# Graph attention layer: the comparison that makes the one-hots takes its row numbers from PSUM

## Chip, cores and metric

The kernel runs on one core of one Trainium2 chip. The metric is device microseconds of one execution, as the median of several runs. Before the change three runs gave 2052.02, 2054.02 and 2054.72 us; the median is 2054.02.

## What is computed

A graph attention layer over 12500 nodes with 128 features and 200000 edges in the order of their target node, with 8 heads of 16 features. Cut to what matters:

```
h = layer_norm(x);  xl = h @ Wl.T + bl;  xr = h @ Wr.T + br;  e = edge_attr @ We.T
z = leaky_relu(xl[src] + xr[dst] + e)              # per edge
logits = sum over each head of z * att
alpha = softmax of logits over the edges of one dst
x1 = x + segment_sum(xl[src] * alpha, dst) + bias
x2 = x1 + relu(layer_norm(x1) @ fc.T) @ proj.T
out = layer_norm(x + x2)
```

Matrices and sums are in float32.

## The kernel before

A first stage computes `xl` for all nodes and stores it in DRAM as `xl_tab`. The main stage works through 112 items. An item is 1792 edges, held as 14 chunks of 128 (an edge is a partition, a chunk a column), together with a window of 128 nodes that starts at the item's base. For each item a one-hot tile `m16` in bf16, of 128 edges x 128 nodes x 14 chunks, says which node of the window each edge goes to. It is used in three ways: as it stands, for the maxima of a node (L689); copied to f32 (`m32`, L977) as the stationary side of the message sums (`sums`, L639); and turned by PE (`flip`, L633) and copied by ACT (`one_hots`, L946) into `mt`, with which the rows of `xr` are spread to the edges (L625) and maxima are sent back (L730).

The loop is a software pipeline with a depth of five, written out by hand: in step w each engine executes a fixed list of instructions that belong to item w (flag `p`), w-1 (`a`), w-2 (`b`), w-3 (`c`) and w-4 (`d`). Nothing reorders these lists; an engine that waits holds up everything behind it in its list. Semaphores count items, so `done(w, k)` means "of item w-k".

POOL issues 14 gathers an item, one for each chunk (L529), that bring the rows of `xl_tab` named by `src` into `gx`. Four items fit in `gx`, so a gather of item w waits until DVE has made the messages of item w-4 (`v_msg`). SP loads an item's indices (`edg`, `drow`; `load_edges`, L364), its edge features and node rows.

What the change touches, in the order of a step:

- ACT converts the edges' target nodes to row numbers in the window, `dl` = `edg` minus the base, as 128 x 14 in bf16 (L957). It stands behind the second relu of z.
- PE computes z group by group (four groups, `z_start` and `z_end`), transposes the window's node rows (L676) and the scan (L679), and then makes the 28 products of the message sums into the bank `pag` (L639). Then come the maxima's candidates (L689), the product for `xr` of the window (L694), the first half of the flip (L633), the third group of z, the carry product from item to item (L708), the fourth group of z, the projection (L719, also into `pag`) and the second half of the flip.
- DVE compares `dl`, broadcast over the nodes, with the constant `node_no` and so makes `m16` (L1254, `v_m`). Next in its list it adds PE's message sums to the running sums (L1259, waits `pe_agg`), then four short instructions up to the reciprocal (L1271), the rest of item w-3's attention up to its statistics (L1292), and `xv`, the window's `xr` (L1296). Then it adds the gathered rows to the third group of z (L1193, `add_xl`), and after ACT's relu of that group (L921) goes on with it; it subtracts from `xv` (L1311) the bf16 copy of it that ACT makes (L982). ACT makes that copy behind the first half of `one_hots` (L946).
- The carry product waits for `xv`, as its result and the product that `xv` is made from lie in one PSUM bank, `pcy`.

A step on DVE ends with the reduction of the second half of the logits (L1212, 128x48); the next step's first transpose on PE (L666) waits for it.

Of the kernel before, what the change touches and what calls it, by code (L numbers as in the profile page):

```python
# [26 lines left out]
P = 128  # L27
N, E, D, H = 12500, 200000, 128, 8
HC = D // H
CH = 14  # L30
# [38 lines left out]
def gnn_kernel(nc, x, ea_t, edges, dst_row, bounds, ln1_w, wlr_t, blr, we_t, att, attn_bias,  # L69
# [3 lines left out]
    with ExitStack() as ctx:  # L73
# [64 lines left out]
        xres = sb("xres", [P, D])  # L138
        dl = sb("dl", [P, 2, CW], BF16)
        runf = sb("runf", [P, 2, P])  # L140
# [59 lines left out]
        mlp_end = pz[:, 1, 0]  # L200
        carry, aggr, mlp_out = pcy[:, 0:AW + H + 1], pag[:, 0:AW], pag[:, 256:256 + D]

        tab_a, tab_b, tab_at = pdx[:, 0:WT], pdx[:, WT:2 * WT], pdx[:, 2 * WT:2 * WT + 1]
# [47 lines left out]

        pe_csum = sem("pe_csum")
        pe_xt = sem("pe_xt"); pe_xm = sem("pe_xm")
# [92 lines left out]
        def _(sp):  # L346
# [17 lines left out]
            def load_edges(w, j):  # L364

                g = sp.value_load(item_i[0:1, 0, bass.ds(w, 1)], min_val=0, max_val=G - 1)
                sp.dma_start(edg[:, j], edges[:, bass.ds(g, 1)].rearrange("p a k c -> p (a k) c")).then_inc(idx_loaded[j], 16)
                sp.dma_start(drow[0:CH * H, j, :], dst_row[bass.ds(g, 1)].rearrange("a c e -> (a c) e")).then_inc(idx_loaded[j], 16)

            def load_xq(w, j):  # L370
# [90 lines left out]
        def _(pool):  # L461
# [56 lines left out]
            def gathers(w, j, r, groups=GROUPS):  # L518
                pool.wait_ge(idx_loaded[j], in_slot(r, j, 0, UN, 32))
                if not (isinstance(w, int) and w < UN):  # L520
# [28 lines left out]
        def _(pe):  # L549
# [98 lines left out]
            def step(w, j, r, lo, hi):  # L648
# [31 lines left out]
                if c:  # L680
                    pe.wait_ge(v_msg, done(w, 3))
                    pe.wait_ge(a_den, done(w, 3))
                    pe.wait_ge(a_m32, done(w, 3))
                    sums((j - 3) % UN, CH if b else LAST)
# [7 lines left out]
                if p:  # L692
                    pe.wait_ge(a_xt, done(w, 0))
                    pe.matmul(xm_ps, xqt[:], w_lr[:, D:2 * D], start=True, stop=True).then_inc(pe_xm, 1)  # L694
                    pe.wait_ge(v_m, done(w, 0))
                    if not (isinstance(w, int) and w < 1):
                        pe.wait_ge(a_mt, done(w, 1, 2, 2))
                    flip(j, 0)
                if a:
                    z_start(w, j, r, 2, groups)  # L700
                    z_end(w, j, 2, groups)
                if b:
# [3 lines left out]
                    if p:  # L706
                        pe.wait_ge(v_xv, done(w, 0))
                    pe.matmul(carry, sel[:, u], accs[:, u], start=True, stop=True).then_inc(pe_carry, 1)  # L708
                if a and p:
                    z_start(w, j, r, 3, groups)  # L710
                    z_end(w, j, 3, groups)
                if d:
                    pe.wait_ge(a_hid, done(w, 4))
                    if c:
                        pe.wait_ge(v_acc, done(w, 3))
                    else:
                        pe.wait_ge(v_y, done(w, 5))
# [137 lines left out]
        def _(act):  # L855

            nc.scalar.preload_act_table_set("natural_log_exp_and_others")
            act.wait_ge(eps_made, 1)

# [3 lines left out]
            def xl_step(b, t, s, lo, hi):  # L863
# [24 lines left out]
                if b == ALL_BATCHES - 4:  # L888
                    act.wait_ge(tables, 1)
                    act.wait_ge(idx_loaded[0], 32)  # L890
                    nc.scalar.activation(dl[:, 0], edg[:, 0, 1], ACT.Identity, bias=minus_base[:, 0:1]).then_inc(a_dl, 1)
# [45 lines left out]
            def step(w, j, r, lo, hi):  # L937
# [10 lines left out]
                if a:  # L948
                    relu(w, 0, groups)
                if d:  # L950
                    act.wait_ge(pe_fc, done(w, 4))
                    nc.scalar.activation(hid[:].rearrange("p a n -> p (a n)"), pnd[:], ACT.Relu).then_inc(a_hid, 1)
                if a:
                    relu(w, 1, groups)
                if p:
                    act.wait_ge(idx_loaded[j], in_slot(r, j, 0, UN, 32))
                    nc.scalar.activation(dl[:, n], edg[:, j, 1], ACT.Identity, bias=minus_base[:, bass.ds(w, 1)]).then_inc(a_dl, 1)  # L957
                if p:
# [131 lines left out]
        def _(dve):  # L1090
            V = nc.vector

            V.memset(eps_t[:], EPS).then_inc(eps_made, 1)

            def groups_of_items():
# [15 lines left out]
            def xl_step(b, t, s, lo, hi):  # L1111
# [60 lines left out]
                if b == ALL_BATCHES - 2:  # L1172
                    dve.wait_ge(idx_loaded[0], 32)
                    V.tensor_tensor(vs[:, 0, :, H], edg[:, 0, 1, 0:CH], edg[:, 0, 2, 0:CH], ALU.not_equal).then_inc(v_last, 1)
# [40 lines left out]
            def step(w, j, r, lo, hi):  # L1215
# [34 lines left out]
                if a:  # L1250
                    times_att(w, 1, groups)
                if p:
                    dve.wait_ge(a_dl, done(w, 0))
                    V.tensor_tensor(m16[:, j], dl[:, n].unsqueeze(1).broadcast_to([P, P, CW]), node_no[:],  # L1254
                                    ALU.is_equal).then_inc(v_m, 1)
                if c:
# [3 lines left out]
                if p:  # L1260
                    dve.wait_ge(idx_loaded[j], in_slot(r, j, 0, UN, 32))
                    V.tensor_tensor(vs[:, j, :, H], edg[:, j, 1, 0:CH], edg[:, j, 2, 0:CH], ALU.not_equal).then_inc(v_last, 1)
# [3 lines left out]
                if p:  # L1266
                    V.tensor_tensor(runf[0:CH * H, n, 1:P], drow[0:CH * H, j, 0:P - 1], drow[0:CH * H, j, 1:P],
                                    ALU.subtract).then_inc(v_diff, 1)
                if c:
                    dve.wait_ge(v_den, done(w, 3))  # L1270
# [336 lines left out]
```

## Time and profile before

| what | value |
|---|---|
| median of three runs | 2054.02 us |
| the profiled execution | 2050.17 us |
| its span (first to last instruction) | 2048.4 us |
| instructions | 64659 |
| granted TensorE clock, mean over the span | 0.995 |
| PE, DVE busy | 1895.7 us, 1896.8 us |
| ACT, POOL busy | 1545.3 us, 1501.2 us |

Busy time is the union of an engine's instructions. An instruction on DVE or ACT that waits for nothing starts a little before the end of the one ahead of it. In a row of the timeline the idle time of the engine just before the instruction, and what ended it, stand in brackets. POOL's time between two gathers, in which its queue issues the next one, is told as a wait for "issue".

### The profile page before, as it was taken

Reading aid. Unit: us, or ns where it says so; the run is one execution under the profiler, and the core shown is the slowest. Engines: PE = TensorE matmul, PEld = TensorE weight load, DVE = VectorE, ACT = ScalarE, POOL = GpSimd, SP = SyncE. Lnnn points to the kernel's source line nnn. Section 1 sums busy time; section 2 is a strip of 40 time slices with the busy share of each in tenths; the row PEclk is TensorE's granted clock in tenths of the full one; section 3 lists DMA queues with packets and bytes.
Section 4 is the critical chain, followed back from the end, with each engine's and each line's share of the span. In section 5 each row is a group of like instructions: output and inputs, shape, how many; then the busy total and the mean of one; then the engine's idle time right before and its main releaser. Section 6 shows DMA issues by size and latency. Waiting matters only on the chain.

```text
span 2048.4 us, 64659 instructions
## 1 busy us (share of the span) xinstructions
PE 1895.7 (93%) x20500; PEld 1815.9 (89%) x20500; DVE 1896.8 (93%) x5722; ACT 1545.3 (75%) x3813; POOL 1501.2 (73%) x1594
## 2 busy tenths in 40 slices
PE   7799999999999999999999999999999999999998
PEld 6689998988988999989889889889988999899887
DVE  8799999999999999999999999999999999999997
ACT  5577777777777777777777777777777777777776
POOL 5577777777777777777777777777777777777772
PEclk9999999999999999999999999999999999999999
DMA  8444444443434344334444444444433344443430
GB/s 246 152 121 123 121 121 122 122 122 121 121 122 121 122 122 121 112 116 121 122 122 122 122 121 122 121 122 122 122 116 113 120 122 122 122 122 121 122 118 25
DMA packets 155978, 250.66 MB, mean 122 GB/s; under 512 B 51696, under 2 KB 116336, under 8 KB 155936
## 3 DMA queue, kind: packets, MB, share of 16 engines
q1 hardware_dynamic: 105920, 147.62, 23.6%
q0 software_dynamic: 50016, 102.53, 17.1%
q8 instruction: 20, 0.33, 0.1%
q14 instruction: 22, 0.18, 0.0%
HBM read 236.18 MB, written 13.83 MB: 122 GB/s over the span
## 4 chain that ended last, share of the span: by engine, by line
POOL 67%; issue 24%; DVE 4%; PE 3%; ACT 1%; DMA 1%; SPq 0%; POOLq 0%; DVEq 0%; ACTq 0%
POOL gx L529 67%; PE pz L616 1%; DVE pf L1122 0%; DVE pst L1145 0%; DMA px<-x_in 0%; DVE lg L1212 0%; PE pz L625 0%; PE pag L790 0%; DVE zl L1206 0%; PE pag L639 0%; PE pz L618 0%; DVE pmv L1134 0%; DVE zl L1199 0%; DVE pz L1193 0%; PE pz L747 0%
## 5 line engine op out<-in xcount | busy, mean ns | idle before, releaser
L529 POOL DMA_INDIRECT gx<-xl_tab,edg x1549 | 1471.6, 950 | 488.2 <-issue 471.7
L616 PE MATMUL pz<-w_e,ea 128*128 128x128 f32 x3126 | 557.0, 283 | 28.5 <-DMA gx<-xl_tab,edg 25.8
L616 PEld LDWEIGHTS pz<-w_e,ea 128*128 128x128 f32 x3126 | 440.7, 192 | 47.4 <-issue 47.1
L977 ACT ACTIVATE m<-m 128x1792 f32<-128x1792 bf16 x111 | 396.5, 3572 | 0.0
L921 ACT ACTIVATE zr<-pz 128x512 f32<-128x512 f32 (+1 forms) x447 | 241.4, 540 | 190.6 <-DVE pz L1193 106.1
L639 PE MATMUL pag<-msg,m 128*128 128x136 f32 x3052 | 372.8, 279 | 0.0
L639 PEld LDWEIGHTS pag<-msg,m 128*128 128x128 f32 x3052 | 361.3, 190 | 0.0
L618 PE MATMUL pz<-gx,ident 128*128 128x128 f32 x1792 | 347.2, 275 | 0.0
L625 PE MATMUL pz<-xrw,mt 128*128 128x128 bf16 x4689 | 336.4, 220 | 0.0
L1199 DVE SCALAR_TENSOR_TENSOR zl<-pz,zr 128x512 f32<-128x512 f32 (+1 forms) x447 | 274.6, 614 | 55.5 <-ACT zr L921 55.5
L625 PEld LDWEIGHTS pz<-xrw,mt 128*128 128x128 bf16 x4689 | 301.9, 98 | 5.5
L1206 DVE TENSOR_TENSOR zl<-zl,pdx 128x512 f32<-128x512 f32 (+1 forms) x447 | 275.3, 616 | 3.9
L618 PEld LDWEIGHTS pz<-gx,ident 128*128 128x128 f32 x1792 | 272.7, 192 | 0.0
L1212 DVE TENSOR_REDUCE lg<-zl 128x64 f32<-128x1024 f32 x224 | 241.4, 1078 | 3.8
L1373 DVE TENSOR_TENSOR msg<-gx,pdx 128x1792 f32<-128x1792 f32 x110 | 221.1, 2010 | 0.0
L946 ACT ACTIVATE mt<-pmt 128x1024 bf16<-128x1024 bf16 x222 | 202.2, 911 | 0.0
L1193 DVE TENSOR_TENSOR pz<-pz,gx 128x256 f32<-128x256 f32 x223 | 125.2, 562 | 28.3 <-PE pz L625 15.4
L633 PE MATMUL pmt<-ident,m 128*128 128x128 bf16 x1568 | 131.8, 224 | 3.4 <-ACT mt L904 1.7
L633 PEld LDWEIGHTS pmt<-ident,m 128*128 128x128 bf16 x1568 | 124.8, 144 | 4.1 <-DVE m L1254 2.0
L1254 DVE TENSOR_TENSOR m<-dl,node_no 128x1792 bf16<-128x1792 bf16 x111 | 120.5, 1086 | 0.0
L661 PE MATMUL pnd<-hnt,w_fc 128*128 128x128 f32 x864 | 119.9, 282 | 0.0
L719 PE MATMUL pag<-w_pr,hid 128*128 128x128 f32 x864 | 119.9, 282 | 0.0
(257 smaller groups left out, 3052.4 us busy)
## 6 DMA issues: line engine op xcount, KB each, us to landing
ea<-ea_t_in SPq DMA_DIRECT2D x112, 896.0 KB
gx<-xl_tab,edg POOLq DMA_INDIRECT x1549
xq<-x_in SPq DMA_DIRECT2D x112, 64.0 KB
xw<-x_in SPq DMA_DIRECT2D x112, 64.0 KB
out_rows<-ob SPq DMA_DIRECT2D x112, 64.0 KB
px<-x_in SPq DMA_DIRECT2D x33, 192.0 KB, 3.6
xl_tab<-pf SPq DMA_DIRECT2D x33, 192.0 KB, 3.0
drow<-dst_row_in SPq DMA_DIRECT2D x112, 56.0 KB
```

The source lines that it names most:

```text
L529: pool.indirect_dma_start(out=gx[:, j, c, :], out_offset=None, in_=rows, in_offset=bass.IndirectOffsetOnAxis(ap=edg[:, j, 0, c:c + 1], axi ...
L616: pe.matmul(pz[:, q % 2, k], ea[:, (j - 1) % 2, (c0 + k) * P:(c0 + k + 1) * P], w_e[:], start=k == 0, stop=False)
L618: pe.matmul(pz[:, q % 2, k], ident[:], gx[:, (j - 1) % UN, c0 + k], start=False, stop=False)
L625: ins = pe.matmul(pz[:, q % 2, k], mt[:, (j - 1) % UN, (c0 + k) * P:(c0 + k + 1) * P], xrw[:, (j - 1) % 2, part], start=False, stop=k == n ...
L633: ins = pe.transpose(pmt[:, k * P:(k + 1) * P], m16[:, j, :, c0 + k], ident16[:])
L639: ins = pe.matmul(aggr, m32[:, s, k], msg[:, k * H:(k + 1) * H].rearrange("p a b -> p (a b)"), start=k == 0, stop=k == n - 1)
L921: nc.scalar.activation(zr[:, c0:c0 + n], pz[:, q % 2, 0:n], ACT.Relu).then_inc(a_relu, 1)
L977: nc.scalar.activation(m32[:, (j - 1) % UN], m16[:, (j - 1) % UN].rearrange("p n c -> p c n")[:, 0:CH], ACT.Copy).then_inc(a_m32, 1)
L1199: V.scalar_tensor_tensor(zl[:, c0:c0 + n], pz[:, q % 2, 0:n], SLOPE / (1.0 - SLOPE), zr[:, c0:c0 + n], ALU.mult, ALU.add).then_inc(v_leak, 1)
L1206: V.tensor_tensor(zl[:, c0:c0 + n], zl[:, c0:c0 + n], att_ps.unsqueeze(1).broadcast_to([P, n, D]), ALU.mult).then_inc(v_att, 1)
L1212: V.tensor_reduce(lg[:, (j - 1) % 2, c0 * H:(c0 + n) * H], zl[:, c0:c0 + n].rearrange("p c (h k) -> p (c h) k", k=HC), AX.X, ALU.add).then ...
L1373: V.tensor_tensor(msg[:, 0:m * H, 0:HC], gx[:, (j - 2) % UN, 0:m].rearrange("p c (h k) -> p (c h) k", k=HC), exp_ps[:, 0:m * H].unsqueeze( ...
```

## The change

The row numbers take another way. SP loads, with the item's other indices, the target nodes a second time as 14 rows of 128 (`dst_i`). ACT subtracts the base and writes the first 14 partitions of a 128 x 128 bf16 tile (`dst16`; its other rows are zeroed once at the start); this instruction stands behind the first relu of z. PE transposes that tile into the bank `pag` (`dl_ps`, beside the message sums' columns), ahead of the message sums. DVE's comparison reads `dl_ps` from PSUM and `node_no` from SBUF. It moves in DVE's list to a place behind the running sums and three further instructions, ahead of the reciprocal. PE's first half of the flip moves behind the carry product, and the projection waits for the comparison. The first item's comparison, made before the loop, stays as it was. Waits on the index loads count three transfers, not two.

```diff
-        dl = sb("dl", [P, 2, CW], BF16)
+        dl = sb("dl", [P, 1, CW], BF16)
+        dst_i = sb("dst_i", [CH, UN, P], I32)
+        dst16 = sb("dst16", [P, 2, P], BF16)
...
+        dl_ps = pag[:, 160:160 + P // 2].bitcast(BF16)
...
+                sp.dma_start(dst_i[:, j, :], dst_row[bass.ds(g, 1)].rearrange("a (c h) e -> (a c) h e", h=H)[:, 0]).then_inc(idx_loaded[j], 16)
... PE
                 if c:
                     pe.wait_ge(v_msg, done(w, 3))
+                if p:
+                    pe.wait_ge(a_dl, done(w, 0))
+                    pe.transpose(dl_ps, dst16[:, j % 2], ident16[:]).then_inc(pe_dl, 1)
+                if c:
                     pe.wait_ge(a_den, done(w, 3))
                     pe.wait_ge(a_m32, done(w, 3))
                     sums((j - 3) % UN, CH if b else LAST)
...
                     pe.matmul(xm_ps, xqt[:], w_lr[:, D:2 * D], start=True, stop=True).then_inc(pe_xm, 1)
-                    pe.wait_ge(v_m, done(w, 0))
-                    if not (isinstance(w, int) and w < 1):
-                        pe.wait_ge(a_mt, done(w, 1, 2, 2))
-                    flip(j, 0)
...
                     pe.matmul(carry, sel[:, u], accs[:, u], start=True, stop=True).then_inc(pe_carry, 1)
+                if p:
+                    pe.wait_ge(v_m, done(w, 0))
+                    if not (isinstance(w, int) and w < 1):
+                        pe.wait_ge(a_mt, done(w, 1, 2, 2))
+                    flip(j, 0)
...
                     pe.wait_ge(a_hid, done(w, 4))
-                    if c:
+                    if p:
+                        pe.wait_ge(v_m, done(w, 0))
+                    elif c:
                         pe.wait_ge(v_acc, done(w, 3))
... ACT
                     relu(w, 0, groups)
+                if p:
+                    act.wait_ge(idx_loaded[j], in_slot(r, j, 0, UN, 48))
+                    nc.scalar.activation(dst16[0:CH, n], dst_i[:, j], ACT.Identity, bias=minus_base[0:CH, bass.ds(w, 1)]).then_inc(a_dl, 1)
...
                     relu(w, 1, groups)
-                if p:
-                    act.wait_ge(idx_loaded[j], in_slot(r, j, 0, UN, 32))
-                    nc.scalar.activation(dl[:, n], edg[:, j, 1], ACT.Identity, bias=minus_base[:, bass.ds(w, 1)]).then_inc(a_dl, 1)
... DVE
             V.memset(eps_t[:], EPS).then_inc(eps_made, 1)
+            V.memset(dst16[:], 0.0).then_inc(eps_made, 1)
...
                     times_att(w, 1, groups)
-                if p:
-                    dve.wait_ge(a_dl, done(w, 0))
-                    V.tensor_tensor(m16[:, j], dl[:, n].unsqueeze(1).broadcast_to([P, P, CW]), node_no[:],
-                                    ALU.is_equal).then_inc(v_m, 1)
...
                     V.tensor_tensor(runf[0:CH * H, n, 1:P], drow[0:CH * H, j, 0:P - 1], drow[0:CH * H, j, 1:P],
                                     ALU.subtract).then_inc(v_diff, 1)
+                    dve.wait_ge(pe_dl, done(w, 1))
+                    V.tensor_tensor(m16[:, j], dl_ps[:, 0:CW].unsqueeze(1).broadcast_to([P, P, CW]), node_no[:],
+                                    ALU.is_equal).then_inc(v_m, 1)
```

## Rows read from the trace of the kernel before

**Rows 1.** The page: engines (us, share, instructions), last chain, and the gather's group.

```profile
PE 1895.7 (93%) x20500; PEld 1815.9 (89%) x20500; DVE 1896.8 (93%) x5722; ACT 1545.3 (75%) x3813; POOL 1501.2 (73%) x1594
...
POOL 67%; issue 24%; DVE 4%; PE 3%; ACT 1%; DMA 1%; SPq 0%; POOLq 0%; DVEq 0%; ACTq 0%
...
L529 POOL DMA_INDIRECT gx<-xl_tab,edg x1549 | 1471.6, 950 | 488.2 <-issue 471.7
```

**Rows 2.** Line L529: ns min/median/max, first and last start; who waited (us, times).

```profile
L529 POOL DMA_INDIRECT gx<-xl_tab,edg x1549: 940/944/1617, 67.3 to 2009.7; - x194
...
  PE pz L616: 25.8, 98
```

**Rows 3.** Groups of 500 to 1500 us: busy us, mean ns; idle before, releaser.

```profile
L529 POOL DMA_INDIRECT gx<-xl_tab,edg x800 | 756.5, 946 | 243.8 <-issue 243.8
```

**Rows 4.** Timeline of DVE (start us, length us), the reduction that ends a step.

```profile
89.39 0.95 DVE L1212 TENSOR_REDUCE lg<-zl 128x48 f32<-128x768 f32 x1
...
191.68 0.95 DVE L1212 TENSOR_REDUCE lg<-zl 128x48 f32<-128x768 f32 x1
...
208.79 0.95 DVE L1212 TENSOR_REDUCE lg<-zl 128x48 f32<-128x768 f32 x1
...
2009.48 0.95 DVE L1212 TENSOR_REDUCE lg<-zl 128x48 f32<-128x768 f32 x1
```

**Rows 5.** Timeline of DVE within the step that begins at 191.68 us.

```profile
192.82 2.01 DVE L1373 TENSOR_TENSOR msg<-gx,pdx 128x1792 f32<-128x1792 f32 x1
...
198.27 1.09 DVE L1254 TENSOR_TENSOR m<-dl,node_no 128x1792 bf16<-128x1792 bf16 x1
199.28 0.30 DVE L1259 TENSOR_TENSOR accs<-tmpa,pag 128x136 f32<-128x136 f32 x1
...
199.89 0.20 DVE L1271 RECIPROCAL rden<-rden 128x8 f32<-128x8 f32 x1
...
201.11 0.33 DVE L1296 SCALAR_TENSOR_TENSOR xv<-pcy,xq_rs,b_lr 128x128 f32<-128x128 f32 x1
201.52 0.43 DVE L1193 TENSOR_TENSOR pz<-pz,gx 128x256 f32<-128x256 f32 x1
...
203.51 0.29 DVE L1311 TENSOR_TENSOR xres<-xv,xrw 128x128 f32<-128x128 f32 x1 [0.29 <-ACT xrw L982]
```

**Rows 6.** Timeline of PE in the same step.

```profile
192.69 0.32 PE L666 MATMUL pch<-ident,lg 128*112 128x128 f32 x1 [0.41 <-DVE lg L1212]
...
195.41 0.28 PE L676 MATMUL pcy<-ident,xq 128*128 128x128 f32 x1
195.53 0.26 PE L679 MATMUL pch<-ident,scan 112*128 112x112 f32 x1
195.63 3.42 PE L639 MATMUL pag<-msg,m 128*128 128x136 f32 x28
...
200.00 0.65 PE L633 MATMUL pmt<-ident,m 128*128 128x128 bf16 x8
...
201.59 0.48 PE L708 MATMUL pcy<-accs,sel 128*128 128x145 f32 x2
201.91 1.05 PE L616 MATMUL pz<-w_e,ea 128*128 128x128 f32 x8
```

**Rows 7.** Timeline of ACT in the same step.

```profile
195.61 0.60 ACT L921 ACTIVATE zr<-pz 128x512 f32<-128x512 f32 x1 [0.29 <-PE pz L625]
...
201.99 0.39 ACT L921 ACTIVATE zr<-pz 128x256 f32<-128x256 f32 x1 [0.68 <-DVE pz L1193]
202.27 1.02 ACT L946 ACTIVATE mt<-pmt 128x1024 bf16<-128x1024 bf16 x1
203.17 0.31 ACT L982 ACTIVATE xrw<-xv 128x128 bf16<-128x128 f32 x1
```

**Rows 8.** Waits of SP's queue: us in total, times, longest us.

```profile
SPq L340 <- PE pz L625: 566.3, 110, 8.4
```

**Rows 9.** Timeline of POOL in the same step.

```profile
198.56 1.61 POOL L529 DMA_INDIRECT gx<-xl_tab,edg  x1 [0.30 <-issue]
```

More of the change, by code:

```diff
@@ L250, in gnn_kernel @@
         pe_fc = sem("pe_fc"); pe_agg = sem("pe_agg"); pe_proj = sem("pe_proj")
-        pe_csum = sem("pe_csum")
+        pe_csum = sem("pe_csum"); pe_dl = sem("pe_dl")
         pe_xt = sem("pe_xt"); pe_xm = sem("pe_xm")
@@ L518, in gathers @@
             def gathers(w, j, r, groups=GROUPS):
-                pool.wait_ge(idx_loaded[j], in_slot(r, j, 0, UN, 32))
+                pool.wait_ge(idx_loaded[j], in_slot(r, j, 0, UN, 48))
                 if not (isinstance(w, int) and w < UN):
@@ L857, in _ @@
             nc.scalar.preload_act_table_set("natural_log_exp_and_others")
-            act.wait_ge(eps_made, 1)
+            act.wait_ge(eps_made, 2)
             act.wait_ge(lr_loaded, 16 * 2)
@@ L889, in xl_step @@
                     act.wait_ge(tables, 1)
-                    act.wait_ge(idx_loaded[0], 32)
+                    act.wait_ge(idx_loaded[0], 48)
                     nc.scalar.activation(dl[:, 0], edg[:, 0, 1], ACT.Identity, bias=minus_base[:, 0:1]).then_inc(a_dl, 1)
@@ L1172, in xl_step @@
                 if b == ALL_BATCHES - 2:
-                    dve.wait_ge(idx_loaded[0], 32)
+                    dve.wait_ge(idx_loaded[0], 48)
                     V.tensor_tensor(vs[:, 0, :, H], edg[:, 0, 1, 0:CH], edg[:, 0, 2, 0:CH], ALU.not_equal).then_inc(v_last, 1)
@@ L1260, in step @@
                 if p:
-                    dve.wait_ge(idx_loaded[j], in_slot(r, j, 0, UN, 32))
+                    dve.wait_ge(idx_loaded[j], in_slot(r, j, 0, UN, 48))
                     V.tensor_tensor(vs[:, j, :, H], edg[:, j, 1, 0:CH], edg[:, j, 2, 0:CH], ALU.not_equal).then_inc(v_last, 1)
```

## The prediction

> **What bounds the kernel now.** I read the page's engine shares and chain first [rows 1]. PE and DVE are both at 93%, yet the chain that ended last is 67% POOL and 24% "issue": the bound by that view is neither of the two busy engines but the stream of row gathers, whose 944 ns are followed by 0.3 us in which the queue only issues the next. The gather's own line [rows 2] and the groups of the middle 1000 us [rows 3] confirm it: 800 gathers in 1000 us, busy 756.5 and 243.8 of issue, so POOL does nothing else and waits for nobody. That is 1000/800 = 1.25 us each and 14 x 1.25 = 17.50 us an item. PE waits for gathers 98 times, 25.8 us in all [rows 2].
>
> Next, how near are the other engines to that pace? One DVE instruction ends every step, the second reduction of the logits [rows 4]. From 191.68 to 208.79 the step took 17.11 us, and PE's rows of that step tell no wait for a gather: early on POOL still has a lead. So the loop of PE, ACT and DVE alone needs 17.11, and POOL's 17.50 covers it by only 0.39 us an item. Over the whole run the 110 intervals from 89.39 to 2009.48 sum to 1920.09 us.
>
> Then the order of time in that step. DVE [rows 5] runs the comparison (L1254) from 198.27 for 1.09 us; the next instruction, the running sums at L1259, starts at 199.28, 1.01 later. It needs PE's 28 sums (L639), which run from 195.63 for 3.42, to 199.05 [rows 6]. So the comparison fills just the time in which DVE would otherwise wait for PE. PE cannot be earlier: its run starts with the transpose at 192.69 that waits for the logits of 191.68, and it is then gapless up to the sums.
>
> **The change part by part**, walked through this step, in its times.
>
> *Dropped from its place.* Behind L1206, which ends where the comparison began, DVE reaches the running sums at 198.27 but PE has them at 199.05 plus the new transpose. The two single transposes ahead of the sums start 0.12 and 0.10 after one another; I take 0.10 for the new one (its bounds: 0, and 0.28, the whole length of one) [rows 6]. 199.15 and 0.03 to be released (as L1311 starts 0.03 after the end of the ACT copy that it waits for, [rows 5, 7]) make 199.18: DVE idles 0.91 us where before it compared.
>
> *Put back four instructions later.* From the running sums to the reciprocal (L1271) there were 199.89 - 199.28 = 0.61 us of DVE work [rows 5], which now stands ahead of the comparison: it begins at 199.79. Its length with one operand in PSUM is not in the trace. Bounds: 1.09 as it is, and 2.01, the same 128x1792 elements in f32 with one PSUM operand (L1373) [rows 5]; below 1.09 I see no reason, since the element count and types stay. I take 1.09, the row with the same types, whose pitch is 1.01. The reciprocal then starts at 200.80, 0.91 late, and the chain up to xv (L1296) with it: 202.02 for 0.33, to 202.35. The addition at L1193 followed xv's end by 0.08, since PE was only just ready [rows 5]. PE now is not late there (the flip no longer stands ahead of this group), and DVE instructions that do not wait overlap by about 0.08: 202.27, 0.75 late.
>
> *The flip behind the carry product.* The carry product (L708) started 0.15 us after xv's end [rows 5, 6]; it waits for xv because both use one bank. It moves to 202.50, and what is queued behind it on PE is now the first flip (L633) as well: 201.91 - 201.59 = 0.32 for the product's pair, so flips from 202.82, 0.65 long, to 203.47 [rows 6]. ACT's copy of the flipped half (L946) followed its relu at 202.27 [rows 7]; the relu, 0.75 later, would allow 203.02, but the flip allows only 203.50. The copy of xv (L982) follows by 203.17 - 202.27 = 0.90: 204.40 for 0.31, to 204.71. DVE's subtraction at L1311 waits for exactly that copy (0.29 idle before it already now), so it starts at 204.74 instead of 203.51: 1.23 late.
>
> *The rest of the step.* From L1311 to the next step's mark DVE takes 208.79 - 203.51 = 5.28 us [rows 4, 5]. I find no wait in it that the shift makes worse, since PE's and ACT's work that it needs moves by the same 1.2 us. The next mark is at 210.02 and the step is 18.34 us.
>
> *Edits at no cost.* ACT's conversion of the row numbers goes ahead of the hidden layer's relu. It takes about the 0.3 us of the one it replaces, and ACT waits 0.29 for PE before the next relu [rows 7]; without that cover it would cost 0.2. The third index transfer adds 7 KB an item on SP's queue. That queue sleeps 566.3 us on old items' PE work [rows 8] and loads indices about two steps ahead; if the transfer were late, POOL would wait for it, and at 18.34 POOL has 0.84 us an item in hand. The memset at the start lies beside the first loads. The projection's new wait for the comparison is met long before, as the flip ahead of it on PE waited for the same.
>
> *POOL's side.* The gather that began at 198.56, while the comparison read two SBUF operands, took 1.61 instead of 0.944 us [rows 9]. All of this contention is small: mean 950 against a median of 944 over 1549 gathers [rows 1, 2], 1549 x 0.006 = 9.3 us. The Trainium skill (SBUF — State Buffer, Who interferes with whom) says that a DVE instruction with two SBUF inputs contends with a GpSimd instruction that reads SBUF; by that rule, and the trace agrees, the new form frees these gathers. But with a step of 18.34 POOL, at 17.50, is no longer what the step waits for, and the 9.3 us lie off the path.
>
> *The sum.* Of the 110 intervals, 109 hold running sums (the first does not): 109 x 18.34 + 17.11 = 2016.2 against 1920.09, +96.1 us. The profiled execution took 2050.17 us (span 2048.4), 3.85 below the median of 2054.02. So 2050.17 + 96.1 = 2146.3, and as a median 2150.1, forecast as 2150 us, 4.7% slower.
>
> Bounds of the walk. If the flip's place cost nothing (PE or ACT catching up 0.48), the step is 17.86: +43.8, 2097.8. If the transpose costs its whole 0.28, the step is 18.52: +115.7, 2169.7. If a wait for gathers stayed besides (25.8/98 = 0.26 a time), 18.78: 2198.1.
>
> **Rivals.** *The comparison loses its rate.* In favour: the only 128x1792 row with a PSUM operand takes 2.01 us [rows 5]; against: its elements are f32. Then the comparison lengthens by 0.92, all of it on the path between the running sums and xv: 18.34 + 0.92 = 19.26, 109 x 19.26 + 17.11 = 2116.5, +196.4, median 2250.4. The Trainium skill (VectorE: DVE Perf Modes, The perf-mode tier table) lists tensor_tensor at 1x with any PSUM operand, which would be this rival; its Vector Engine (DVE) Microarchitecture Reference (5.1 Performance modes) lists conditions of 2x_1P that ask for 16-bit types and unit steps and not for SBUF, which would be my 1.09. No row here decides between them.
>
> *POOL stays the bound and loses its contention: faster.* If what the new order adds to the engines' loop stays under the 0.39 us that POOL covers, the item still takes 14 gathers, and these shed up to 9.3 us: 2050.17 - 9.3 = 2040.9, median 2044.7, 0.45% faster. For it: the 1.61 us gather beside the comparison [rows 9]. Against it: PE would have to deliver the sums at least half a microsecond earlier, and it has no gap to take that from [rows 6]. A loop that just touches 17.5 gives no change.
>
> **How the numbers follow.** The walk as taken, with its bounds 2097.8 to 2198.1: 0.82. The slower comparison: 0.12. POOL still the bound: 0.06, of which 0.05 is faster and 0.01 no change (within 0.2%, about what a measurement of this kernel can tell). So slower 0.94. The range takes the first case's bounds, 2095 to 2200, and leaves out little more than the rivals' 0.18.
>
> **What would show it.** Right: L1259 idles about 0.9 us each item, released by PE's sums; the comparison's row still has 1.09 us; PE idles about 1 us ahead of L708, on DVE; L1311 waits about 0.8 on ACT's copy; the mark's pitch is 18.3; POOL waits for DVE's messages instead of issuing without end, and gathers over 1.3 us vanish. Wrong: a pitch of 17.4 to 17.5 with POOL still gapless; a comparison near 2 us; or L1311's wait at its old 0.3, which would say that the flip's new place is free.

## The result and the profile after

The changed kernel takes 2189.09 us as the median of four runs (2188.06 to 2189.41), against 2054.14 us for the kernel before (2052.02 to 2054.72). The ratio is 1.0661, with a 95% interval of 1.0649 to 1.0674: 6.6% slower. The forecast was 2150 us with a range of 2095 to 2200. So the side and the range held, and some 39 us are missing from the sum.

The page of the changed kernel first: engines (us, share, instructions), the granted TensorE clock in tenths over 40 slices, the DMA queues that carry instructions (packets, MB, share), the chain that ended last, and the gather's group.

```profile
PE 1964.0 (90%) x20611; PEld 1897.8 (87%) x20611; DVE 1883.2 (86%) x5723; ACT 1570.8 (72%) x3813; POOL 1492.0 (68%) x1594
...
PEclk9899999999999999999999999999999999999999
...
q8 instruction: 20, 0.33, 0.1%
q14 instruction: 23, 0.19, 0.0%
...
PE 57%; DVE 32%; issue 4%; ACT 4%; DMA 1%; SPq 1%; DVEq 0%; ACTq 0%
...
L533 POOL DMA_INDIRECT gx<-xl_tab,edg x1549 | 1462.4, 944 | 614.2 <-issue 490.3
```

In [rows 1] the chain was 67% POOL; now POOL is not in it, and PE and DVE hand the time to each other. DVE and POOL have 14 and 9 us less busy time than before and PE has 68 us more; no busy share tells why the span grew by 138.7 us (2187.1 against 2048.4). The order of time within one step tells it.

Timeline of DVE in the changed kernel, in the step that begins at 202.22 us (start, length, then the idle time before it and what ended it). The lines answer to [rows 5]: the running sums are now L1267, the comparison L1278, `xv` L1307, the addition to the third group L1205, the subtraction L1322; L1224 is the mark of [rows 4].

```profile
202.22 0.95 DVE L1224 TENSOR_REDUCE lg<-zl 128x48 f32<-128x768 f32 x1
...
208.23 0.68 DVE L1218 TENSOR_TENSOR zl<-zl,pdx 128x512 f32<-128x512 f32 x1
209.73 0.30 DVE L1267 TENSOR_TENSOR accs<-tmpa,pag 128x136 f32<-128x136 f32 x1 [0.83 <-PE pag L643]
...
210.35 1.08 DVE L1278 TENSOR_TENSOR m<-pag,node_no 128x1792 bf16<-128x1792 bf16 x1
211.35 0.19 DVE L1282 RECIPROCAL rden<-rden 128x8 f32<-128x8 f32 x1
...
212.55 0.33 DVE L1307 SCALAR_TENSOR_TENSOR xv<-pcy,xq_rs,b_lr 128x128 f32<-128x128 f32 x1
212.80 0.42 DVE L1205 TENSOR_TENSOR pz<-pz,gx 128x256 f32<-128x256 f32 x1
...
215.28 0.29 DVE L1322 TENSOR_TENSOR xres<-xv,xrw 128x128 f32<-128x128 f32 x1 [0.79 <-ACT xrw L993]
...
220.61 0.95 DVE L1224 TENSOR_REDUCE lg<-zl 128x48 f32<-128x768 f32 x1
```

Where the comparison stood, DVE now idles for 0.83 us until PE's sums are there. The comparison takes 1.08 us with its operand in PSUM, and the subtraction waits 0.79 us for ACT's copy. The same step on PE (the lines answer to [rows 6]; L688 is the new transpose, L712 the carry product, L637 the flip):

```profile
206.08 0.26 PE L683 MATMUL pch<-ident,scan 112*128 112x112 f32 x1
206.18 0.22 PE L688 MATMUL pag<-ident,dst 128*128 128x128 bf16 x1
206.24 3.46 PE L643 MATMUL pag<-msg,m 128*128 128x136 f32 x28
...
211.09 0.50 PE L629 MATMUL pz<-xrw,mt 128*128 128x128 bf16 x6
213.03 0.49 PE L712 MATMUL pcy<-accs,sel 128*128 128x145 f32 x2 [1.44 <-DVE xv L1307]
213.35 0.64 PE L637 MATMUL pmt<-ident,m 128*128 128x128 bf16 x8
```

The sums follow the new transpose by 0.06 us. PE idles 1.44 us ahead of the carry product, on `xv`, and the flip is queued behind it. In the kernel before, the last products of the third group (L629 here, L625 there) stood almost next to the carry product, which began at 201.59 [rows 6]:

```profile
200.98 0.50 PE L625 MATMUL pz<-xrw,mt 128*128 128x128 bf16 x6
```

PE ended them 9.80 us behind the mark then and 9.37 now, 0.43 earlier, as the flip no longer stands ahead of them. With the 0.11 us between them and the carry product before, and the 0.90 by which that product starts later, this makes the 1.44.

This step takes 18.39 us. But the steps are not alike. Busy time by step in the changed kernel, each stretch from mark to mark (us; busy time and instructions of PE, PEld, DVE, ACT, POOL; the mean granted clock; DMA share; GB/s):

```profile
220.61:239.04 18.43, 16.78 (x187) 16.22 (x186) 16.28 (x49) 13.69 (x33) 13.86 (x16) 1.00 0.42 121
239.04:257.38 18.34, 16.32 (x182) 15.76 (x182) 16.20 (x49) 13.68 (x33) 14.06 (x15) 1.00 0.40 113
257.38:276.64 19.26, 17.32 (x178) 16.62 (x178) 16.26 (x48) 13.76 (x33) 14.40 (x16) 0.91 0.38 104
276.64:294.99 18.35, 16.81 (x189) 16.38 (x187) 16.20 (x49) 13.65 (x33) 14.07 (x15) 1.00 0.44 132
294.99:314.17 19.18, 17.35 (x180) 16.79 (x179) 16.30 (x48) 13.68 (x33) 14.32 (x16) 0.91 0.37 104
```

From 257 us on nearly every second step is long. The long ones here have a mean clock of 0.91, the short ones 1.00. Of the 110 steps 62 have a mean of 18.35 us and 48 a mean of 19.16. PE's timeline where the clock falls, against the same instructions one step of full clock earlier (both of the changed kernel):

```profile
231.41 0.48 PE L712 MATMUL pcy<-accs,sel 128*128 128x145 f32 x2 [1.42 <-DVE xv L1307]
231.73 0.64 PE L637 MATMUL pmt<-ident,m 128*128 128x128 bf16 x8
232.21 1.11 PE L620 MATMUL pz<-w_e,ea 128*128 128x128 f32 x8
...
268.34 0.82 PE L712 MATMUL pcy<-accs,sel 128*128 128x145 f32 x2 [1.44 <-DVE xv L1307]
268.95 1.06 PE L637 MATMUL pmt<-ident,m 128*128 128x128 bf16 x8
269.81 1.96 PE L620 MATMUL pz<-w_e,ea 128*128 128x128 f32 x8
```

The granted clock goes to its lower level (1.2 GHz) at 268.16 us, near the end of PE's idle 1.44 us, and stays there for 3.41 us. The carry product, the flip and the fourth group of z take nearly twice as long, and the flip is what ACT and then DVE wait for. In the kernel before the clock stays at its upper level (2.4 GHz) from 99.3 to 2017.6 us.

### The profile page after: what moved, and what is told of

It reads as the page before. It is cut to its first block, busy times and chain, and to the rows that moved or that the text cites. A ratio compares the mean times of both kernels' runs of the same rounds, so it can differ in the third digit from the quotient of the medians.

```text
span 2187.1 us, 65137 instructions
## 1 busy us (share of the span) xinstructions
PE 1964.0 (90%) x20611; PEld 1897.8 (87%) x20611; DVE 1883.2 (86%) x5723; ACT 1570.8 (72%) x3813; POOL 1492.0 (68%) x1594
## 3 DMA queue, kind: packets, MB, share of 16 engines
q0 software_dynamic: 50016, 102.53, 17.5%
## 4 chain that ended last, share of the span: by engine, by line
PE 57%; DVE 32%; issue 4%; ACT 4%; DMA 1%; SPq 1%; DVEq 0%; ACTq 0%
PE pag L643 17%; PE pz L620 11%; PE pz L629 7%; PE pz L622 7%; DVE lg L1224 6%; DVE m L1278 5%; PE pmt L637 4%; DVE zl L1218 3%; ACT mt L957 3%; PE pcy L712 3%; PE pag L730 2%; PE pnd L665 2%; DVE zl L1211 2%; DVE xv L1307 2%; DVE attn L1288 1%
## 5 line engine op out<-in xcount | busy, mean ns | idle before, releaser
L620 PE MATMUL pz<-w_e,ea 128*128 128x128 f32 x3126 | 600.8, 302 | 1.4 <-issue 0.4
L620 PEld LDWEIGHTS pz<-w_e,ea 128*128 128x128 f32 x3126 | 480.9, 210 | 7.3 <-issue 2.8
L629 PE MATMUL pz<-xrw,mt 128*128 128x128 bf16 x4689 | 346.4, 223 | 0.5 <-ACT mt L957 0.5
L629 PEld LDWEIGHTS pz<-xrw,mt 128*128 128x128 bf16 x4689 | 314.2, 101 | 8.4 <-ACT mt L957 0.6
L957 ACT ACTIVATE mt<-pmt 128x1024 bf16<-128x1024 bf16 x222 | 203.1, 915 | 69.5 <-PE pmt L637 69.5
L1224 DVE TENSOR_REDUCE lg<-zl 128x64 f32<-128x1024 f32 x224 | 241.0, 1076 | 3.8
L712 PE MATMUL pcy<-accs,sel 128*128 128x145 f32 x220 | 62.4, 371 | 156.9 <-DVE xv L1307 156.9
L712 PEld LDWEIGHTS pcy<-accs,sel 128*128 128x128 f32 x220 | 36.9, 210 | 172.7 <-issue 172.7
L637 PE MATMUL pmt<-ident,m 128*128 128x128 bf16 x1568 | 151.4, 246 | 2.6 <-DVE m L1278 1.3
L637 PEld LDWEIGHTS pmt<-ident,m 128*128 128x128 bf16 x1568 | 141.7, 149 | 5.7 <-DVE m L1278 1.5
L1322 DVE TENSOR_TENSOR xres<-xv,xrw 128x128 f32<-128x128 f32 x111 | 32.4, 292 | 114.6 <-ACT xrw L993 114.6
L1205 DVE TENSOR_TENSOR pz<-pz,gx 128x256 f32<-128x256 f32 x223 | 123.6, 554 | 6.9 <-PE pz L629 6.6
```

Of the source, the lines that this page charges most:

```text
L620: pe.matmul(pz[:, q % 2, k], ea[:, (j - 1) % 2, (c0 + k) * P:(c0 + k + 1) * P], w_e[:], start=k == 0, stop=False)
L629: ins = pe.matmul(pz[:, q % 2, k], mt[:, (j - 1) % UN, (c0 + k) * P:(c0 + k + 1) * P], xrw[:, (j - 1) % 2, part], start=False, stop=k == n ...
L637: ins = pe.transpose(pmt[:, k * P:(k + 1) * P], m16[:, j, :, c0 + k], ident16[:])
L957: nc.scalar.activation(mt[:, j, c0 * P:(c0 + m) * P], pmt[:, 0:m * P], ACT.Copy).then_inc(a_mt, 1)
L1224: V.tensor_reduce(lg[:, (j - 1) % 2, c0 * H:(c0 + n) * H], zl[:, c0:c0 + n].rearrange("p c (h k) -> p (c h) k", k=HC), AX.X, ALU.add).then ...
```

## The experiments

Two theories stood at first. Theory O: the order alone makes the new step (the comparison behind the running sums, the flip behind the carry product), and the missing 39 us are PE's clock. Against it: the operand in PSUM, or the way to it, costs something of its own.

### The flip ahead of the carry product

The changed kernel with the first flip one place earlier, so that it doesn't wait for `xv`:

```diff
                     z_end(w, j, 2, groups)
+                if p:
+                    ... the flip and its two waits
                 if b:
                     ... carry product, waits for xv
-                if p:
-                    ... the flip and its two waits
```

> The changed kernel with one edit: the first half of the flip stands ahead of the carry product instead of behind it. Theory O (the order costs: DVE idles for PE's sums, the carry product waits for xv, the flip queued behind it holds up ACT's copy and L1322; PE's idle 1.44 us also lowers its clock in every second step): L1322's wait falls from 0.79 to about 0.3, PE's gap from 1.44 to about 0.9, the undisturbed step from 18.36 to about 17.87; near 2100 us if the clock then stays up, near 2140 if it still falls in every second step. Theory P (the new path costs: PSUM operand, transpose, third index transfer): nothing moves, 2189.

Measured: 2097.55 us (2095.91 to 2099.81), ratio to before 1.0213 (1.0198 to 1.0229). The steps have a mean of 17.88 us, none is over 18.1, and the clock stays at its upper level from 102.0 to 2064.6 us. Waits of this kernel (us in total, times, longest):

```profile
PE pcy L717 <- DVE xv L1307: 92.7, 109, 0.9
DVE accs L1267 <- PE pag L643: 90.8, 109, 0.9
...
DVE xres L1322 <- ACT xrw L993: 33.0, 111, 0.7
```

DVE's wait for the sums is the changed kernel's 90.8 us to the digit; the wait at L1322 is back at 33.0 us (114.6 in the changed kernel), and PE's idle time ahead of the carry product is 92.7 / 109 = 0.85 us instead of 1.44. So the flip's place is worth 91.5 us of the 135: 109 x 0.48 = 52 as the prediction had priced it (its lower bound was 2097.8), and about 39 from the clock, which no longer falls.

### Five products in PE's gap

The changed kernel with five products of the identity with itself ahead of the carry product, to fill the gap:

```diff
                         pe.wait_ge(a_sel, done(w, 3))
+                    if p and d:
+                        pe.wait_ge(a_hid, done(w, 4))
+                        for k in range(5):
+                            pe.matmul(pnd[:, 0:P], ident[:], ident[:], start=True, stop=True)
                     if p:
                         pe.wait_ge(v_xv, done(w, 0))
```

> The changed kernel with five products of the identity that nobody reads, put on PE in the time in which it waits for xv (about 1.1 of the 1.44 us idle). Theory O: the clock stays at its upper level, every step takes 18.36 instead of 18.36 and 19.15 in turn; 109 x 0.36 = 39 us less than 2189, near 2150. If the clock's fall only goes along with the delay and costs nothing, the time stays at 2189 or grows by what the products delay.

Measured: 2242.99, 2257.99, 2280.17 and 2280.72 us in four runs, a miss for both theories. In the trace, of the run of 2257.99, 97 steps have a mean of 18.30 us and none of them is over 18.7; but 13 have a mean of 27.1. PE at the start of one of them, and the instruction queues of the page:

```profile
q8 instruction: 138, 2.26, 0.5%
...
q14 instruction: 23, 0.19, 0.0%
```

```profile
276.95 0.79 PE L620 MATMUL pz<-w_e,ea 128*128 128x128 f32 x2 [7.24 <-issue]
277.53 0.63 PE L622 MATMUL pz<-gx,ident 128*128 128x128 f32 x2
```

PE waits 7.24 us for no engine, and the queue that brings PE's instructions has 138 packets instead of 20. The Trainium skill (Runtime: NRT & Kernel Launch, Instruction fetch mechanics) says that a taken branch whose target isn't in the engine's window of instructions makes it fetch them by DMA before it goes on; the trace agrees, as two of these packets come at 272.5 us, within PE's idle time, and the 7.24 us are the price here. In the changed kernel no packet of this queue comes between 270 and 2156 us; here they go on coming in each round of the loop that has a long step, and in the stretches without one they stop. The five products had made the loop longer. The granted clock falls in the long steps too, so their 27.1 us are not the wait alone. The whole time thus tells little of the filler, but one stretch does: in the 35 steps from 1332 to 1973 us no packet comes, the gap is filled, the clock stays at its upper level, and the steps have a mean of 18.30 us, as theory O wants. Why only 13 rounds of the loop show the wait isn't settled.

### The order alone

The kernel before with nothing but the two moves; the comparison keeps its operand in SBUF:

```diff
-                    flip(j, 0)          # ahead of the third group of z
...
                     pe.matmul(carry, ...)
+                    flip(j, 0)          # behind the carry product
...
-                    V.tensor_tensor(m16[:, j], dl[:, n]..., node_no[:], ALU.is_equal)   # ahead of the running sums
...
+                    V.tensor_tensor(m16[:, j], dl[:, n]..., node_no[:], ALU.is_equal)   # ahead of the reciprocal
```

> The kernel before with the order of the changed one alone: the comparison stands behind the running sums and three further instructions, the flip behind the carry product; the row numbers come from SBUF as before, with no transpose and no third transfer. Theory O: steps of 18.29 (18.36 less 0.07 for the transpose), and 19.1 wherever the clock falls: 2140 to 2182 us. Theory P: 2054, as before.

Measured: 2149.37 us (2147.73 to 2149.94), ratio 1.0469 (1.0453 to 1.0485). 94 steps have a mean of 18.24 us, and 16 steps, with a fallen clock, 19.07. So most of the loss is there without a PSUM operand: 4.7% of the 6.6%. The clock's price in this kernel is 16 x 0.83 = 13 us; in the changed kernel 48 x 0.81 = 39. The difference of 39.7 us between the two kernels is thus 26 us of clock and 110 x 0.11 = 12 us of a longer undisturbed step, of which the transpose explains 0.06 an item and the rest is open. What makes the clock fall in 48 steps of the one and in 16 of the other isn't settled: PE's gaps ahead of the carry product are as long in both, 157.5 us in 109 here and 156.9 in the changed kernel.

This kernel also shows what the PSUM operand is good for. The gather's own line (ns min/median/max, first and last start), in this kernel, whose one-hot comparison reads two SBUF operands, and then in the changed one:

```profile
L529 POOL DMA_INDIRECT gx<-xl_tab,edg x1549: 939/947/1622, 67.6 to 2084.5; - x194
```

```profile
L533 POOL DMA_INDIRECT gx<-xl_tab,edg x1549: 938/944/1059, 72.4 to 2126.4; - x194
```

The long gathers are gone: the mean is 983.9 ns here and 944.1 in the changed kernel, 1549 x 0.0398 = 62 us of POOL's time. By their times in the traces every gather over 1.3 us, 73 here and 8 in the kernel before, overlaps a comparison. The 219 that overlap one have a mean of 1139.6 ns here, and 217 such in the changed kernel 943.9, so the comparison accounts for some 43 of the 62 us. But in neither does anyone wait for a gather, so these 62 us are worth nothing.

### The operand alone, at the old place

The kernel before with the transposed row numbers as operand, but with comparison and flip at their old places. The row numbers lie in the bank `pnd`, where the hidden layer's result must have been read first:

```diff
+        dl_ps = pnd[:, 0:P // 2].bitcast(BF16)
...
+                    pe.wait_ge(a_dl, done(w, 0))
+                    if d:
+                        pe.wait_ge(a_hid, done(w, 4))
+                    pe.transpose(dl_ps, dst16[:, j % 2], ident16[:]).then_inc(pe_dl, 1)
                     ... message sums
...
-                    dve.wait_ge(a_dl, done(w, 0))
-                    V.tensor_tensor(m16[:, j], dl[:, n]..., node_no[:], ALU.is_equal)
+                    dve.wait_ge(pe_dl, done(w, 1))
+                    V.tensor_tensor(m16[:, j], dl_ps[:, 0:CW]..., node_no[:], ALU.is_equal)
```

> The changed kernel with the order of the kernel before: row numbers through the transpose and a PSUM operand, but the transpose writes the bank pnd (free between the hidden layer's relu and the next transpose), so that the comparison and the flip can stand at their old places. Theory O: the comparison keeps 1.08 us, the engines' loop stays near 17.1 and POOL bounds at 14 x 1.247 = 17.46 without gathers over 1.1 us: 2045 to 2050, up to 9 us under 2054. Theory P: at least 2150; a part of the loss remains.

Measured: 2059.75 us (2056.78 to 2060.57), ratio 1.0031 (1.0021 to 1.0042): a miss, slower than before instead of a little faster. PE's timeline in the step that begins at 196.75 us:

```profile
200.60 0.26 PE L683 MATMUL pch<-ident,scan 112*128 112x112 f32 x1
200.82 0.22 PE L690 MATMUL pnd<-ident,dst 128*128 128x128 bf16 x1
200.94 1.28 PE L643 MATMUL pag<-msg,m 128*128 128x136 f32 x9
```

The sums begin 4.19 us behind the mark; in [rows 4, 6] it was 195.63 - 191.68 = 3.95. Those 0.24 us are two thirds of the 0.39 that POOL covered. The steps have a mean of 17.51 us from the start, and nobody waits for a gather, so the loop of PE, ACT and DVE now needs 17.5 by itself; what adds the rest is not traced. The next two kernels ask whether the loss lies with the place of the transpose and its wait, or with the operand.

### The operand alone, without a new wait on PE

The same, with the row numbers in free columns of the bank `pcy` and the transpose just ahead of the window's, so that PE doesn't wait for the hidden layer ahead of the sums. DVE's comparison waits for ACT's copy of the window as well, and PE's product for the window's `xr`, which writes the same bank, for the comparison:

```diff
-        dl_ps = pnd[:, 0:P // 2].bitcast(BF16)
+        dl_ps = pcy[:, 160:160 + P // 2].bitcast(BF16)
...
+                    pe.wait_ge(a_dl, done(w, 0))
+                    pe.transpose(dl_ps, dst16[:, j % 2], ident16[:]).then_inc(pe_dl, 1)
                     pe.transpose(xt_ps, xq[:, j % 2], ident[:]).then_inc(pe_xt, 1)
...
                     dve.wait_ge(pe_dl, done(w, 1))
+                    dve.wait_ge(a_xt, done(w, 0))
                     V.tensor_tensor(m16[:, j], dl_ps[:, 0:CW]..., node_no[:], ALU.is_equal)
```

> The kernel before with the comparison's row numbers from PSUM, everything at its old place in the lists; other than in the run with the old place before, the transposed row numbers lie in free columns of the bank of the carry (pcy), so that no wait for the hidden layer stands ahead of the message sums, and the transpose follows the window's transpose without a wait of its own. Theory A (what the earlier run with the old order lost was its wait for the hidden layer and the late transpose, not the operand): PE's sums start only about 0.06 us later than before, the loop of PE, ACT and DVE needs about 17.2 us, POOL bounds again at 14 x 1.25 = 17.50 or a little less (gathers at 947), and the time is 2045 to 2055. Theory B (the path through PSUM itself costs what that run lost): 2059 or more, with steps of 17.5 to 17.6 and no wait of PE for gathers. The first gather of the rows of xl starts at about 71 us as in the other kernels with the third index transfer, if that transfer is what delays the start.

Measured: 2164.65 us (2161.59 to 2167.66), ratio 1.0561 (1.0547 to 1.0575), another miss of both. Three steps of four are what theory A wants (84 steps, mean 17.24 us); 25 have a mean of 22.6, and the first took 19.3. DVE in one of the long steps, and the queue:

```profile
273.81 0.29 DVE L1229 BATCH_NORM_STATS2 xq_st<-xq 128x6 f32<-128x128 f32 x1 [1.40 <-issue]
276.60 0.42 DVE L1234 TENSOR_TENSOR_SCAN scan<-runf,pch 112x128 f32<-112x128 f32 x1 [2.49 <-issue]
```

```profile
q14 instruction: 148, 1.21, 0.2%
```

It is the story of the five products, on another engine: DVE waits 1.40 and 2.49 us for no one, and its instruction queue has 148 packets instead of 23. The suspect is the one wait more an item on DVE, against the bank `pcy`; the next kernel decides.

### The operand alone, with one wait less

The last kernel without DVE's wait for the transpose itself; ACT's copy comes after it in any case, as PE makes the row numbers first:

```diff
                 if p:
-                    dve.wait_ge(pe_dl, done(w, 1))
                     dve.wait_ge(a_xt, done(w, 0))
                     V.tensor_tensor(m16[:, j], dl_ps[:, 0:CW]..., node_no[:], ALU.is_equal)
```

> The run before this one (the row numbers in free columns of pcy, all else at its old place) without one of the two waits that DVE has ahead of the comparison: the one on ACT's copy of the transposed window stays, and it follows the transpose of the row numbers, as PE does that first. There, three steps in four took 17.17 to 17.38 us and every fourth 20.8 to 23.9, in which DVE waits for issue with nothing else late, and DVE's instruction queue (q14) had gone from 23 packets to 148; one added wait an item, four in the loop's body, is all that DVE's list has more than in the run with the old place and bank pnd, which had 23 packets. Theory A (DVE's loop had just outgrown what it keeps of its code, and the operand in PSUM has no price of its own): q14 is back at about 23 packets, no step is over 18, the loop of PE, ACT and DVE needs about 17.2, POOL bounds at 14 x 1.249 = 17.49, the time is 2045 to 2056, less than the run with bank pnd. Theory B (DVE's stalls come from what it does with bank pcy): the long steps stay, 2160 or so.

Measured: 2045.00 us (2044.68 to 2047.30) against 2048.63 us for the kernel before on the same chip; ratio 0.9984 (0.9975 to 0.9993). It is the fastest of the kernels here that do the whole work, by 0.16%, which is under the 0.2% that the prediction took as tellable. No step is over 18 us and q14 is back at 23 packets, so the wait was the cause and the bank was not. The gather's line and who waited for it, in this kernel, and its chain of waits:

```profile
L533 POOL DMA_INDIRECT gx<-xl_tab,edg x1549: 940/944/1067, 69.5 to 2006.1; - x194
...
  PE pz L620: 6.5, 27
```

```profile
POOL 54%; issue 21%; DVE 11%; PE 10%; ACT 2%; SPq 1%; DMA 1%; POOLq 0%; DVEq 0%; ACTq 0%
```

Early steps run at 17.2 to 17.4 us, some 45 of them, until POOL's lead is used up; then their mean is POOL's 14 x 1.249 = 17.49, and the chain is POOL's again. The operand in PSUM, put where the old one was, lets the gathers' mean fall from 950.0 to 946.0 ns, 1549 x 0.0040 = 6.2 us. The stream of gathers starts 2.2 us later (69.50 against 67.28 us): its first waits for the last stores of `xl_tab`, and four of the new index transfers, some 0.5 us each, stand ahead of them in SP's queue. So 4.0 us of gain are left, next to 3.6 measured.

### One product in PE's gap

The filler again, as a single product of 128x512, so that PE's loop grows by little:

```diff
+                    if p and d:
+                        pe.wait_ge(a_hid, done(w, 4))
+                        pe.matmul(pnd[:], ident[:], w_fc[:], start=True, stop=True)
                     if p:
                         pe.wait_ge(v_xv, done(w, 0))
```

> The changed kernel with one more product on PE, 128x512 in f32 of the identity with constant weights, put between the projection's bank's last reader and the carry product, into a bank that nothing reads until it is written again; about 0.9 us of PE work in the 1.44 us in which PE waits for xv. Theory A (every second step of the changed kernel is 0.79 us longer only because the granted clock falls after PE's idle 1.44 us ahead of the carry product): the clock stays at 0.99, all steps are 18.3 to 18.4, and the time is about 2150, 39 us less than the changed kernel, although PE does more. Theory B (the long steps have another cause and the clock's fall goes with it without a price): about 2189 or, with the added work on the path, more. Five such products had made PE's loop longer and brought transfers of instructions; with one the instruction queue should stay at 20 packets.

Measured: 2140.97 us (2139.37 to 2145.24), ratio 1.0453 (1.0437 to 1.0469), with q8 at 20 packets. The same stretches by step as above (busy time and instructions, then the granted clock), in this kernel:

```profile
233.60:251.91 18.31, 17.35 (x185) 16.10 (x184) 16.23 (x49) 13.69 (x33) 13.74 (x16) 1.00 0.39 116
251.91:270.26 18.35, 17.30 (x183) 15.90 (x182) 16.20 (x49) 13.75 (x33) 13.87 (x15) 1.00 0.41 125
270.26:288.55 18.29, 17.56 (x187) 16.31 (x186) 16.20 (x49) 13.70 (x33) 13.93 (x15) 1.00 0.39 117
```

No step is long, and the clock stays at its upper level from 99.3 to 2106.4 us. PE does 1.08 us of useless work an item, which leaves 0.45 us of the gap, and yet the kernel is faster than the changed one: by the ratios, each to the kernel before on its own chip, by 0.0208 or 43 us. Of these, 48 x 0.81 = 39 are the long steps. By the two profiles the difference is 47.5 us from first to last mark, as the undisturbed steps are also 0.08 us shorter here (18.27 against 18.35); the cause of that is open.

### One gather less

The kernel before with 13 gathers an item, from the fifth item on. PE waits for one gather fewer, and one chunk keeps the rows of an earlier item:

```diff
-                    for c in range(c0, c0 + m):
+                    for c in range(c0, c0 + (1 if q == 2 and not (isinstance(w, int) and w < UN) else m)):
```

> The kernel before with one of the 14 gathers of each item (chunk 9) left out from the fifth item on; that chunk keeps the rows of an earlier item. Theory A (POOL's gathers bound the kernel before at 14 x 1.25 us, and the loop of the other engines needs 17.11): steps fall from 17.50 to about 17.1, PE's waits for gathers vanish, and the time is about 2054 - 0.39 x 106 = 2013 to 2018. Theory B (PE and DVE at 93% bound it, and POOL only keeps their pace): no change, 2054.

Measured: 2016.04 us (2014.41 to 2016.92), ratio 0.9834 (0.9819 to 0.9849). The steps have a mean of 17.14 us, PE no longer waits for gathers, and the chain that ended last is now:

```profile
PE 49%; DVE 37%; ACT 8%; issue 5%; SPq 1%; DMA 0%; DVEq 0%; ACTq 0%
```

So the prediction's first reading holds: POOL, at 73% busy, was the bound, and the loop of the engines that are 93% busy had a slack of 0.32 us an item (17.46 - 17.14, by the means of the steps). The time is within the 2013 to 2018 that theory A gave.

## Why the prediction was right, and where it was not

*What bounds the kernel.* Held: with one gather less the mean step went from 17.46 to 17.14 us, where [rows 4] had put the loop of the other engines at 17.11.

*The comparison's rate.* Held: 1076 to 1098 ns over its 111 instances (median 1082), against 1.09 us in [rows 5]. The rule of the Trainium skill (VectorE: DVE Perf Modes, The perf-mode tier table) that would have made it twice as long isn't borne out for this shape; the measurement decides, and the conditions in the Trainium skill's Vector Engine (DVE) Microarchitecture Reference (5.1 Performance modes) go with it.

*The walk through the step.* Taken from the mark, the comparison was put at 8.11 us and came at 8.13; `xv` at 10.34 and 10.33; the carry product at 10.82 and 10.81; the flip at 11.14 and 11.13; ACT's copy at 11.82 and 11.81; the subtraction at 13.06 and 13.06. Its wait was to be about 0.8 and was 0.79. The transpose was taken at 0.10 and cost 0.06; DVE's idle time ahead of the sums was taken at 0.91 and was 0.83. The undisturbed step, forecast at 18.34 us, has a mean of 18.35.

*The sum.* This step failed: it multiplied one step by 109, as if all were alike. It had PE idle about 1 us ahead of the carry product, on DVE; it priced the delay by that gap but put at nothing what the gap does to PE's clock. The gap itself was 1.44 us, as the prediction counted the later `xv` and not the 0.43 us that PE gains ahead of it when the flip leaves. At the gap the granted clock fell, and 48 of 110 steps cost 0.81 us more each, 39 us in all. That is nearly all of what the sum lacks: the marks' 110 intervals grew by 137.1 us (from 1920.1 to 2057.2) where 96.1 were forecast, 41.0 more; 38.9 are the clock, and 1.0 the first interval, which took 18.12 and not 17.11. The start came 3.5 us later (first mark at 92.88, before 89.39 [rows 4]) and the end behind the last mark was 1.9 us shorter, which the sum had left out. The third index transfer, which the prediction put among the edits at no cost, goes with the later start: the first gather starts at 69.5 to 72.4 us in the seven kernels that have it and at 66.9 to 67.6 in the three that don't. That PE's clock is the cause is shown by the product in the gap: 43 us back. The gap is a condition and not the whole cause, since with the order alone an equal gap had the clock fall in 16 steps.

*The range.* That the time lies in it is in part luck. Its upper part was made of a transpose that costs 0.28 us and of waits for gathers; the transpose cost 0.06 and nobody waited for a gather. What took the time up to 2189 was the clock, which stood in none of the bounds.

*The bounds.* "If the flip's place cost nothing" was 2097.8; the kernel with the flip ahead of the carry product took 2097.55. Its steps have a mean of 17.88 us where that bound had 17.86, with the clock at its upper level.

*POOL.* Held: gathers over 1.3 us vanished, POOL waits 102.2 us for DVE's messages, and nobody waits for POOL. The prediction had freed 9.3 us of contention; 1549 x (950.0 - 944.1) / 1000 = 9.1 were. This goes with the rule that it cited from the Trainium skill (SBUF — State Buffer, Who interferes with whom), and with the order alone, which kept both operands in SBUF, the mean went the other way, to 983.9 ns. But the mean isn't the operand's alone: with the flip ahead of the carry product, and the same operand, it was 952.2 ns with no gather over 1.08 us.

*The rival in which POOL stays the bound.* It was given 0.06 and 2044.7 us, 9.3 less than before. It is what the operand does when the order is left as it was, with the chain POOL's, but the gain is 3.6 us: that this kernel's 2045.00 us look like the 2044.7 is chance, as the kernel before took 2048.63 on that chip. The rival failed for this change by the reason that the prediction gave, the order, not by a price of the operand. Two kernels on the way there lost the gain again: one to the transpose's place and its wait on PE (sums 0.24 us later an item), one to a wait too many on DVE.

## What to carry to other kernels

Ask of a change that brings two edits at once what each is worth at the other's old place: here the operand gains 3.6 us at best, and the order that came with it loses 4.7%. When a new order leaves a gap on PE, price the gap twice: the wait itself, and the work behind it at the lower clock in case the clock falls; a place for useful work in the gap, or an instruction that is moved out from behind the wait, is worth more than it looks. And when a test adds instructions to a tight loop, read the instruction queues' packets before the time is believed.

## What was not expected of the hardware

- The clock's fall in this kernel is periodic: 3.41 us at the lower level in nearly every second step, each costing 0.81 us, with PE 90% busy over the span. Gaps of 0.85 and 0.45 us at the same place in each step had none of it; 1.44 us did, in 48 steps of one kernel and 16 of another.
- When instructions are fetched within the loop (148 packets of DVE's queue instead of 23, 138 of PE's instead of 20), the price comes at once: some 5.4 us (DVE, 22.6 against 17.24) or 8.8 us (PE, 27.1 against 18.3) in a long step, with the fall of the clock in it. On DVE a single wait an item, four in the loop's body, made the difference between 2045.00 and 2164.65 us.
- DVE's two-operand comparison in bf16 runs as fast with one operand in PSUM (median 1082 ns) as with both in SBUF (1085 ns).
- Contention of a 1.09 us comparison with the gathers depends on when it falls: with both operands in SBUF a gather that overlaps one has a mean of 980 ns with the comparison at its old place and 1140 at its new one, and all gathers have 950.0 and 983.9.
